# Mask rows from one copy, the last norms and relus on other engines, and a new order at the ends

## The diff under test

Five things change. The mask is written to DRAM once, not in four copies, and each group's rows are read from that one copy by all 128 partitions. The loads at the start are issued in another order. For groups 13 to 17 the relu on ScalarE and the sum on GpSimd become one operation of VectorE (`sum_here`: max with 0, then add). The third norm goes from ScalarE to VectorE for groups 15, 16 and 17 (`norm_here`) and to GpSimd for groups 12 and 13 (`norm_pool`). The lists of all engines have a new order at the start, in which many steps move by a place or two, and from group 14 on; in the middle each engine's steps for one turn of the loop keep their number and shift by a place. The lists of the ends are shown here.

```diff
@@ -15,7 +15,6 @@
 U = 2
 UL = 3
 UM = 3
-COPIES = 4
 V = 8
 LEAD = 3
 TRAIL = 3
@@ -24,9 +23,9 @@
 CHUNKS = [(0, 8), (8, 16), (16, 24), (24, 32), (32, 40), (40, 48), (48, 52), (52, 56), (56, 60), (60, 62), (62, 64)]
 EARLY_CHUNKS = 6
 DIRECT = 15
-SUM_VECTOR = ()
-NORM_VECTOR = ()
-NORM_POOL = ()
+SUM_VECTOR = (13, 14, 15, 16, 17,)
+NORM_VECTOR = (15, 16, 17,)
+NORM_POOL = (12, 13,)
 EPS = 1e-5
 TINY = 1e-13
 LOWEST = -3.0e38
@@ -322,7 +321,7 @@
 
             def store_mask():
                 sp.wait_ge(mask_cast, 1)
-                sp.dma_start(masks.rearrange("c b q -> b c q"), mask_nat[:].unsqueeze(1).broadcast_to([B, COPIES, Q])).then_inc(mask_stored, 16)
+                sp.dma_start(masks, mask_nat[:]).then_inc(mask_stored, 16)
 
             def load_bias():
                 sp.dma_start(w_outT[:], w_outT_dram).then_inc(w_out_loaded, 16)
@@ -351,8 +350,8 @@
                     wait_slot(sp, masked_ready, g, UL)
                     if g < UL:
                         sp.wait_ge(mask_stored, 16)
-                    copies = rows(masks, g).rearrange("c b q -> c (b q)").unsqueeze(1)
-                    sp.dma_start(slot(mask_all, g, UL), copies.broadcast_to([COPIES, P // COPIES, size(g) * Q])
+                    row = masks[START[g]:START[g + 1]].rearrange("b q -> (b q)").unsqueeze(0)
+                    sp.dma_start(flat(slot(mask_all, g, UL)), row.broadcast_to([P, size(g) * Q])
                                  ).then_inc(mask_loaded[g % UL], 16)
 
             def store(c):
@@ -360,26 +359,26 @@
                 sp.dma_start(out[:, CHUNKS[c][0]:CHUNKS[c][1]], result(c)).then_inc(stored, 16)
 
 
+            load_tokens(0)
             load_mask()
-            load_tokens(0)
             load_tokens(1)
+            load_bias()
             load_tokens(2)
-            load_bias()
+            load_tokens(4)
             store_mask()
+            load_context(1)
+            load_rest()
             load_tokens(3)
-            load_map()
+            load_context(2)
+            load_mask_rows(1)
             load_context(0)
             load_mask_rows(0)
-            load_context(1)
-            load_mask_rows(1)
+            load_tokens(6)
+            load_map()
+            load_mask_rows(3)
             load_mask_rows(2)
-            load_tokens(4)
             load_tokens(5)
-            load_context(2)
-            load_mask_rows(3)
             load_context(3)
-            load_rest()
-            load_tokens(6)
             for g in range(7, 18):
                 load_tokens(g)
                 load_context(g - 3)
@@ -391,16 +390,16 @@
             load_context(17)
             load_mask_rows(17)
             store(1)
+            store(2)
             store(0)
+            store(4)
             store(3)
-            store(2)
             store(5)
-            store(4)
+            store(6)
             store(7)
-            store(8)
-            store(6)
             store(10)
             store(9)
+            store(8)
             sp.wait_ge(stored, 16 * len(CHUNKS))
 
         @block.gpsimd
@@ -508,56 +507,78 @@
...
             add_bias(16)
-            mask_context(16)
-            scale1(17)
+            centre2(15)
+            norm_pool(12)
             mask_context(17)
-            sum_x2(12)
-            centre2(15)
-            sum_x2(13)
+            add_bias(17)
             centre2(16)
-            add_bias(17)
-            sum_x2(14)
+            norm_pool(13)
             centre2(17)
-            sum_x2(15)
             keep(13)
-            sum_x2(16)
             late_root(18)
+            keep(14)
             late_root(19)
-            keep(14)
-            sum_x2(17)
+            keep(15)
+            pool_add(1)
             late_root(20)
-            pool_add(1)
+            keep(16)
+            keep(17)
             pool_add(3)
             pool_add(5)
-            keep(15)
-            keep(16)
-            keep(17)
 
@@ -672,109 +693,149 @@
...
-            copy_probs(13)
+            exponentials(14)
+            guess(15)
+            copy_xn1(17)
+            copy_probs(14)
+            copy_x1(15)
+            copy_x2(10)
+            copy_mapped(15)
+            copy_x2(11)
+            guess(16)
             copy_gate(10)
-            exponentials(14)
-            copy_xn1(17)
-            guess(15)
-            copy_x2(11)
-            copy_x1(15)
-            clip_attended(13)
-            copy_probs(14)
-            copy_gate(11)
-            norm3(12)
             exponentials(15)
             copy_x2(12)
-            guess(16)
-            clip_attended(14)
+            copy_gate(11)
+            copy_mapped(16)
             copy_x1(16)
             copy_probs(15)
             copy_gate(12)
-            norm3(13)
+            guess(17)
             exponentials(16)
-            copy_mapped(16)
-            guess(17)
+            copy_x2(13)
             copy_x1(17)
-            clip_attended(15)
+            norm3(14)
+            copy_gate(13)
             copy_probs(16)
             copy_mapped(17)
-            norm3(14)
             exponentials(17)
-            clip_attended(16)
             load_gelu()
             copy_probs(17)
-            copy_x2(13)
             gelu(0)
-            norm3(15)
-            clip_attended(17)
+            copy_x2(14)
             gelu(1)
-            copy_x2(14)
             gelu(2)
-            copy_gate(13)
+            copy_gate(14)
             gelu(3)
             copy_x2(15)
-            copy_gate(14)
             gelu(4)
-            norm3(16)
+            gelu(5)
             copy_gate(15)
             copy_x2(16)
-            norm3(17)
-            gelu(5)
+            gelu(6)
+            gelu(7)
             copy_gate(16)
             copy_x2(17)
-            gelu(6)
-            gelu(7)
             copy_gate(17)
@@ -963,122 +1024,169 @@
...
             stats2(15)
+            invert(13)
+            stats3(12)
             sum_x1(16)
-            stats3(12)
-            invert(13)
             scale_attended(13)
             stats2(16)
+            sum_here(13)
             newton(15)
-            scan(17)
-            maximum(15)
-            stats3(13)
-            sum_x1(17)
             invert(14)
             scale_attended(14)
+            stats3(13)
+            maximum(15)
+            scan(17)
+            sum_here(14)
             newton(16)
+            sum_x1(17)
+            stats3(14)
             stats2(17)
             maximum(16)
-            stats3(14)
+            gather(0)
+            newton(17)
             invert(15)
-            gather(0)
+            rank(0, 0, 1)
             scale_attended(15)
-            rank(0, 0, 2)
-            newton(17)
+            rank(0, 1, 2)
+            sum_here(15)
             rank(0, 2, 3)
+            stats3(15)
+            rank(0, 3, 4)
             maximum(17)
+            rank(0, 4, 6)
             invert(16)
-            rank(0, 3, 4)
+            rank(0, 6, 7)
             scale_attended(16)
-            rank(0, 4, 5)
-            stats3(15)
-            rank(0, 5, 8)
+            rank(0, 7, 8)
+            sum_here(16)
+            late_shift(18)
+            rank(0, 8, 9)
+            norm_here(15)
+            invert(17)
             stats3(16)
-            rank(0, 8, 9)
-            late_shift(18)
-            invert(17)
             scale_attended(17)
             select(0)
-            vector_add(0)
-            stats3(17)
+            sum_here(17)
             late_shift(19)
             select(1)
+            norm_here(16)
+            select(2)
+            stats3(17)
+            select(3)
+            vector_add(8)
             late_shift(20)
-            select(2)
-            select(3)
             vector_add(2)
+            norm_here(17)
+            vector_add(6)
             select(4)
+            vector_add(0)
+            gather(1)
+            vector_add(4)
+            rank(1, 0, 1)
             select(5)
-            vector_add(4)
-            gather(1)
-            vector_add(6)
-            rank(1, 0, 8)
-            vector_add(8)
+            rank(1, 1, 8)
+            vector_add(10)
             rank(1, 8, 9)
             vector_add(7)
+            select(6)
             select(7)
-            select(8)
-            vector_add(10)
-            select(6)
             vector_add(9)
             select(10)
             select(9)
+            select(8)
 
@@ -1221,110 +1329,158 @@
...
             turn_scores(0)
+            turn_x2(13)
             turn_x1(17)
+            map_context(17)
+            feed_forward(13, 15)
             turn_probs(16)
-            map_context(17)
             scores(17)
-            attend(16, -1)
-            turn_x2(13)
+            attend(16, 13)
+            turn_x2(14)
+            turn_probs(17)
             pe.wait_ge(mapped_ready, NG)
-            warm(4)
-            turn_probs(17)
             warm(4)
             attend(17, -1)
             turn_dropped(0)
-            turn_x2(14)
```

(285 more changed lines are left out.)

66 lines of the change are left out of this document (41 added, 25 removed).

## The computation

```python
x = x + (scan_over_positions(layernorm(x) @ w_in.T + b_in, decay=sigmoid(a), gain=b) @ w_out.T + b_out)

xn = layernorm(x)                                # cross attention, batch by batch
scores = einsum('bph,bqh->bpq', xn, ctx)
a = softmax(scores * mask) * mask
alpha = a / (sum(a) + 1e-13)
x = x + relu(einsum('bpq,bqh->bph', alpha, ctx) @ map_W.T + map_b)

xn = layernorm(x)                                # feed forward with a router
s = einsum('bld,d->bl', xn, w_router)
_, top = top_k(s, 96)                            # 96 of the 128 positions of each batch
out = xn.at[top].set(gelu(xn[top] @ w_block))
x = x + out
```

## The kernel as it stood

| | |
|---|---|
| time, median of 2 runs | 167.34 us (167.21 to 167.46) |
| the profiled execution's own time | 166.59 us |
| its span | 164.7 us |
| TensorE matmuls busy | 140.2 us (85%) |
| VectorE busy | 137.6 us (84%) |
| ScalarE busy | 125.6 us (76%) |
| GpSimd busy | 112.9 us (69%) |
| moved by DMA | 17.05 MB, mean 103 GB/s |
| idle warming matmuls | 108, 17.9 us of TensorE |

### Profiler output for the unedited kernel

One profiled execution on the slowest core, in us unless ns is written; L12 is line 12 of the kernel. 1 busy time (PEld: TensorE's weight loads), 2 busy tenths in 40 slices (PEclk: granted clock), 3 DMA queues, 4 the chain that ended last, 5 costly groups with the idle time before them and its releaser, 6 DMA issues. The chain is left out here.

```text
span 164.7 us, 3441 instructions
## 1 busy us (share of the span) xinstructions
PE 140.2 (85%) x1048; PEld 126.1 (77%) x1048; DVE 137.6 (84%) x392; ACT 125.6 (76%) x312; POOL 112.9 (69%) x118
## 2 busy tenths in 40 slices
PE   4779089979999999999999999999997888796720
PEld 4757087878898988989899898989896677675710
DVE  0693566999799999999999999998888997888992
ACT  3524243569989999999999999999999999995000
POOL 5187278397788967969687696965763288794900
PEclk9999957999999999999999999999999999999695
DMA  4849964835252552423303101000000000059756
GB/s 97 209 108 229 271 193 137 244 126 186 75 178 63 120 129 65 146 67 93 87 35 113 39 31 51 14 0 0 6 0 0 0 4 0 0 157 284 216 163 204
DMA packets 17872, 17.05 MB, mean 103 GB/s; under 512 B 1983, under 2 KB 16063, under 8 KB 17855
## 3 DMA queue, kind: packets, MB, share of 16 engines
q1 hardware_dynamic: 17279, 16.77, 35.5%
q10 hardware_dynamic: 576, 0.07, 0.3%
HBM read 12.52 MB, written 4.32 MB: 102 GB/s over the span
## 5 line engine op out<-in xcount | busy, mean ns | idle before, releaser
L871 DVE BATCH_NORM_STATS2 bn<-xs 128x6 f32<-128x256 f32 x96 | 35.7, 419 | 8.4 <-DMA xs<-in_x 7.4
L470 POOL TENSOR_TENSOR xs<-att,xs 128x512 f32<-128x512 f32 (+1 forms) x18 | 21.6, 1198 | 21.9 <-ACT att L664 21.9
L656 ACT ACTIVATE xn<-xs,shift,rstd 128x128 f32<-128x128 f32 x64 | 26.6, 496 | 0.2 <-DVE shift L833 0.2
L623 ACT ACTIVATE probs<-s_ps,negmax,rstd 128x120 f32<-128x120 f32 x64 | 23.8, 453 | 2.7 <-DVE negmax L915 2.5
L444 POOL TENSOR_TENSOR c_masked<-cT_in,mask_all 128x480 f32<-128x480 f32 (+1 forms) x18 | 19.8, 1101 | 4.7 <-DMA cT_in<-in_cT 2.9
L434 POOL TENSOR_TENSOR xn<-xs,rstd 128x512 f32<-128x512 f32 (+1 forms) x18 | 17.1, 951 | 8.2 <-DVE rstd L831 8.2
L1196 PEld LDWEIGHTS wide<-block_in,xn3T 128*128 128x128 f32 x128 | 16.5, 191 | 6.4 <-issue 4.3
L454 POOL TENSOR_TENSOR xs<-xs,bias 128x512 f32<-128x512 f32 (+1 forms) x18 | 20.8, 1158 | 0.0
L846 DVE TENSOR_TENSOR_SCAN yT<-decay_row,h_ps 128x512 f32<-128x512 f32 (+1 forms) x18 | 19.6, 1088 | 1.1 <-PE h_ps L1132 1.1
L463 POOL TENSOR_TENSOR xn<-xs,bn 128x512 f32<-128x512 f32 (+1 forms) x18 | 17.2, 956 | 4.0 <-DVE bn L871 4.0
L1142 PE MATMUL o_ps<-w_outT,yT 128*128 128x128 f32 x128 | 18.4, 287 | 1.8 <-DVE yT L846 1.8
(11 more groups left out here) (88 smaller groups left out, 284.8 us busy)
## 6 DMA issues: line engine op xcount, KB each, us to landing
xs<-in_x SPq DMA_DIRECT2D x14, 256.0 KB, 7.9
mask_all<-masks SPq DMA_DIRECT2D x14, 240.0 KB
cT_in<-in_cT SPq DMA_DIRECT2D x14, 240.0 KB, 4.6
out<-gate SPq DMA_DIRECT2D x6, 512.0 KB, 4.4
out<-gate SPq DMA_DIRECT2D x3, 256.0 KB, 2.6
xs<-in_x SPq DMA_DIRECT2D x4, 128.0 KB, 3.6
cT_in<-in_cT SPq DMA_DIRECT2D x4, 120.0 KB, 2.5
mask_all<-masks SPq DMA_DIRECT2D x4, 120.0 KB
```

The lines of the kernel that those rows point to most:

```text
L470: nc.gpsimd.tensor_tensor(rows(xs, g), slot(att, g), rows(xs, g), ALU.add).then_inc(x2_ready, 1)
L623: last = nc.scalar.activation(probs[:, g % U, j], s_view[:, j], ACT.Exp, bias=negmax[:, g % V, j:j + 1], scale=stat(rstd, g, LN2)[:, j:j + 1])
L656: last = nc.scalar.activation(rows(xn3, g)[:, j], rows(xs, g)[:, j], ACT.Identity, bias=stat(shift, g, LN3)[:, j:j + 1], scale=stat(rstd, ...
L871: last = nc.vector.bn_stats(pair, rows(xs, g)[:, j:j + 2].rearrange("p j d -> p d j"))
```

## On the chip

Faster: a run takes 1.8% less time than it did.

| | before | after |
|---|---|---|
| time, median | 166.44 us (10 runs, 165.82 to 167.98) | 163.67 us (11 runs, 163.03 to 164.43) |
| ratio, with its 95% interval | | 0.9816 (0.9783 to 0.9849) |
| span of the profiled execution | 164.7 us | 161.6 us |
| VectorE busy | 137.6 us | 144.8 us |
| ScalarE busy | 125.6 us | 118.2 us |

The changed kernel is 1.8% faster; the interval of its ratio reaches from 1.5% to 2.2%, so whether it is over or under the 2% of the forecast's chances is not decided. The forecast was 162.5 us with a range of 158.8 to 166.5 us, and the time lies inside it. The kernel before measured somewhat lower in these runs than in the two of the first table.

The account below looks back on a forecast made before the run. ScalarE was taken to pace the last groups, and TensorE to be full in the middle, with no gain there. 167.3 - 3.8 (end) - 1.0 (start) = 162.5 us, range 158.8 to 166.5 us.

Parts of the forecast that it names:

- the forecast's chances: Whole kernel: faster by over 2% 0.68, within 2% 0.26, slower by over 2% 0.06.
- 1 us of gain at the start: Start: tokens go first and the mask is written once instead of four times, shortening VectorE's and GpSimd's waits; 1 us.
- 3.8 us at the end: Last groups: ScalarE gives up 9.3 us of norms and relus; gates come forward by what VectorE leaves, an estimated 3.8 us.
- starting figure of 167.3 us: Whole kernel: the time before the change, from which the forecast subtracted its gains of 3.8 and 1.0 us.
- The step on the start that failed: Start: mask rows are read at the same bytes, all from one copy; with tokens first, 1 us gained.
- the strongest way to the other side: VectorE limits the last 40 us, gates end only 1 us earlier; late mask rows cost 2 us early; about 168.5 us.
- The step on the end that failed: Last groups: ScalarE paces them, so relieving it brings the gates forward by 3.8 us; the chain behind hardly shortens.
- its own terms for VectorE: Last groups: eight added norm operations at most 2.7 us, five fused sums at most 3.4 us; together "5 us or so".

## Review

### Why the forecast was right in its number and wrong in its terms

The forecast put 1 us of gain at the start and 3.8 us at the end, and so came to 162.5 us. Measured is 163.67 us, 2.8 us under the kernel before by the medians, where the forecast had a gain of 4.8 us from its starting figure of 167.3 us. Both terms of the sum were wrong: by the spans the start brought 4.6 us and the end cost 1.5 us. The errors have opposite signs and cancel in part, so that the time fell inside the range is luck.

**The main cause of the gain is the form of the reads of the mask rows.** Before, each such transfer had 4 as its outermost dimension, for the four copies, with 32 partitions under it; now it has 128 rows. With this change alone the kernel took 162.77 us against 166.19 us, a ratio of 0.9749 (0.9662 to 0.9836). With one copy in memory and the old form kept for the reads it took 168.19 us against 166.37 us. So the gain comes from how the transfer is laid out, and not from fewer copies, fewer bytes written or reading from one place. In the old form one copy was even slower than four, by 1.8 us; four copies read in the new form were not tried. The reads sit in the same queue as the loads of tokens: the median load of 256 KB of tokens took 7.9 us from issue to landing in the kernel before, 4.1 us with one copy alone and 9.1 us with the old form of the reads put back. Before, the tokens of group 4 were taken up at 18.31 us, after VectorE had waited 4.52 us; with one copy alone it waited 1.27 us for them.

The wait seems to have had a second cost. These are stretches of the kernel before (busy PE, PEld, DVE, ACT, POOL, then TensorE's clock, DMA share, GB/s):

```profile
18.00:20.00 2.00, 0.00 (x0) 0.00 (x0) 1.66 (x5) 0.05 (x1) 0.07 (x1) 1.00 0.96 325
20.00:22.00 2.00, 0.88 (x4) 0.91 (x5) 1.97 (x5) 0.95 (x4) 1.70 (x2) 0.56 0.62 186
22.00:24.00 2.00, 2.00 (x11) 2.00 (x11) 0.76 (x6) 0.84 (x2) 1.31 (x2) 0.50 0.59 185
```

and of the changed kernel:

```profile
20.00:22.00 2.00, 1.75 (x13) 1.43 (x12) 1.93 (x4) 1.19 (x4) 2.00 (x3) 1.00 0.96 332
22.00:24.00 2.00, 1.30 (x12) 1.33 (x13) 2.00 (x6) 0.64 (x2) 1.58 (x2) 1.00 0.50 158
```

TensorE was busy 0.59 us from 16 to 18 us and not at all from 18 to 20 us, and then its clock was at or near the lower of its two levels (0.50 of full speed) until about 26 us; in the changed kernel it stayed at the upper one. At the scan of group 2 the changed kernel led by 3.2 us, at that of group 3 by 5.2 us, and in the kernel before VectorE waited 1.07 us for TensorE just there. How much of these 2 us the clock made was not separated.

The Trainium skill, "DMA: Bandwidth & Descriptors", Rules for kernel authors, says that a transfer's slowest dimension sets how many DMA engines it may use, so that "an outermost dim of size c < 16" keeps it to at most c of the 16. By that rule each mask read had 4 engines before and has 16 now. The rates go the way the rule says: from 14 to 16 us the kernel before moved 254 GB/s, and that with one copy alone 400 GB/s. But no view of the traces lists the engines of one transfer, and the mean share of all 16 engines read 1.07 in the slow stretch and 1.05 in the fast one, so it shows no idle engines. The number 4 is the page's and not measured: that the form costs the time is shown, by which mechanism is not.

**The step on the start that failed** was "the rows are read at the same bytes, all from one copy", priced at 1 us and, as the strongest way to the other side, at a loss of 2 us. The bytes were right, and the rate was taken to be the same. The profile before had the sign in it: the DMA share was over 1 for 4 us at 254 to 256 GB/s from 14 us on, though the same kernel moved 325 GB/s in the 2 us behind them (first row above). The term was mis-sized: by the spans one copy alone is worth 164.7 - 161.3 = 3.4 us, and the whole new start 4.6 us.

**The new orders of the start bring little beside it.** With the new loads and lists of the start and the old end the kernel took 161.82 us, ratio 0.9687, span 160.1 us, 1.2 us of span less than with one copy alone; the intervals of the two ratios overlap, so this part is not settled. The orders depend on each other: new loads and one copy on the old lists gave 0.9987. There VectorE first stood 2.7 us for the turned mask that the new order asks for late, and a lead of 3.1 us that was left at the scan of group 3 was gone at that of group 5, after TensorE had idled from 30 to 32 us and its clock had fallen to 0.50. The new lists on the old loads and four copies gave 1.0109, the new end included.

**The step on the end that failed** was that the gates would come forward by 3.8 us because ScalarE is relieved, and the end with them. ScalarE was indeed relieved, and its last gate ends at 146.38 us instead of 150.55 us. But that lead came from the start: with the new start and the old end, where ScalarE was not relieved, the last gate ends at 145.88 us. The work went to the one engine that does the whole last chain. The forecast's 3.8 us were also not worked out: its own terms for VectorE, 2.7 and 3.4 us, make 6.1 and not "5 us or so", and no sum leads from there to 3.8. Timeline of the changed kernel at the last two norms, and the add of GpSimd beside them:

```profile
136.10 2.47 DVE L965 TENSOR_SCALAR xn<-xs,rstd,shift 128x128 f32<-128x128 f32 x2
136.31 2.17 POOL L313 TENSOR_TENSOR gate<-gate,xs 128x1024 f32<-128x1024 f32 x1
...
143.56 0.59 DVE L965 TENSOR_SCALAR xn<-xs,rstd,shift 128x128 f32<-128x128 f32 x2
...
144.69 0.38 ACT L660 ACTIVATE xn3T<-t_ps 128x256 f32<-128x256 f32 x1 [3.35 <-PE t_ps L1205]
...
145.88 2.79 DVE L313 TENSOR_TENSOR gate<-gate,xs 128x1024 f32<-128x1024 f32 x1
...
148.60 0.16 DVE L981 TENSOR_SCALAR score<-gate 128x16 f32<-128x16 f32 x1
```

ScalarE stands 3.35 us for the turn of the last group, which waits for a norm in VectorE's list. The five moved sums took 3.5 us, as forecast. The norms took 4.2 us where 2.7 us were forecast: undisturbed, one takes 0.33 us, and most of the difference is one norm that was held to 2.2 us beside GpSimd's add. VectorE's adds grew from 6.5 to 8.6 us; the one from 145.88 us took 2.79 us, beside an add of GpSimd, and not 1.2 us. The forecast had no term for such meetings. With the three norms back on ScalarE, where it was idle, and everything else as changed, the kernel took 162.17 us instead of 163.67 us, and its span was 160.1 instead of 161.6 us; the adds were back at 6.4 us. So moving these norms to VectorE costs 1.5 us in the changed kernel. Of these, 0.9 us are there when the score of the last ranking ends (148.76 against 147.87 us); the other 0.6 us lie behind VectorE's last operation, among the stores, and why is open.

The new order of the last ranking costs too, which the time with the norms put back hides. From the end of the score to the end of the ranking (the `dropped` operation) 5.34 us pass in the changed kernel, with or without the norms, and 4.00 us with the new start and the old end. The new list has one chunk's select inside the ranking, and a longer add ahead of it:

```profile
148.68 1.21 DVE L313 TENSOR_TENSOR gate<-gate,xs 128x1024 f32<-128x1024 f32 x1
149.82 0.28 DVE L995 MAX8 top<-o_ps 16x8 f32<-16x128 f32 x1
150.03 1.28 DVE L1016 COPY_PREDICATED gate<-h_ps,xn 128x1024 f32<-128x1024 uint32 x1
```

The selects behind the ranking then take 0.5 us less, so some 0.85 us are lost. With the norms back the score ended 1.0 us earlier than with the old end (147.87 against 148.85 us), and nearly all of this lead went in the ranking: both kernels have a span of 160.1 us. The norms back and the old order of the ranking together were not tried. On the old start the new end cost more, 169.48 against 167.31 us, and why more is open; the moved sums and relus were not tried alone.

**The strongest way to the other side** had half of it right: VectorE did become the limit of the end. Its other half, mask rows landing late from one place, did not come: GpSimd waited 1.3 us for them in the changed kernel and 1.0 us before. Reading from one place did cost in the old form of the reads, 168.19 against 166.37 us with four copies.

### What to carry to other kernels

Look at the outermost dimension of every transfer that repeats rows over partitions, not at its bytes: laying a read out as 4 x 32 instead of 128 took the median landing of the loads around it from 4.1 to 9.1 us here, and the sign was a DMA share of 1.07 to 1.14 at 254 to 256 GB/s, in a kernel that moved 325 GB/s right behind. A wait of all engines may cost more than its length: here TensorE's clock was halved for some 6 us after it. When work is moved off a full engine, count what the receiving engine has to do in the chain behind it; here the relief of ScalarE brought nothing to set against the norms' 1.5 us, since VectorE did every step of the last ranking but the two turns. And two experiments that both keep one part of a change (here the one copy) can't acquit it: change that part alone before blaming what is left.

### What the runs showed of the hardware that was not expected

A VectorE operation that meets one of GpSimd can be held to about its end. In the changed kernel four norms of 128x128 took 1.10 us together while GpSimd was idle; two took 2.47 us when GpSimd ran an add from 136.31 to 138.48 us, and they ended at 138.57 us. In the kernel before the score of 128x16 took 2.15 us beside an add of GpSimd, and 0.16 us in the changed kernel without one:

```profile
150.44 3.05 POOL L314 TENSOR_TENSOR gate<-gate,xs 128x1024 f32<-128x1024 f32 x1 [2.08 <-DVE gate L955]
...
151.37 2.15 DVE L920 TENSOR_SCALAR score<-gate 128x16 f32<-128x16 f32 x1
```

The Trainium skill, "SBUF — State Buffer", Who interferes with whom, says that VectorE in its modes with two ports, which `tensor_scalar` can enter, shares a pair of ports with GpSimd, and that whichever issues first has the pair for its whole instruction while the other is blocked. The trace agrees: the score, issued second, ended at 153.52 us, GpSimd's add at 153.49 us.
